# Attention and FFN layer on eight cores: softmax denominators with ones in four 32-column tiles

### What is the reference?

```python
def layer(x):                                  # x: [2048, 1024], 16 heads of 64
    h = layernorm(x)
    q, k, v = split(h @ w_qkv + b_qkv)
    q = q + (q @ a_q) @ b_q * 2.0              # per head, rank 16
    v = v + (v @ a_v) @ b_v * 2.0
    p = softmax(q @ k.T * 64 ** -0.5)          # per head, 2048 x 2048
    x = x + (p @ v) @ w_proj + b_proj
    h = layernorm(x)
    # bitlinear: rows rounded to 8 bits by their largest value, weights to -1, 0, 1 by the mean of |w|
    return x + bitlinear(silu(bitlinear(h, w_gate)) * bitlinear(h, w_up), w_down)
```

### What was edited?

The ones of a step were two matmuls on 64 columns of the array, one for each head. Now two steps are taken together: head `a` of step `o` goes to the 32 columns of tile `2a + o`, so four matmuls on 32 columns lie side by side, and bank 7 holds the even and the odd steps of each head in quadrants of their own. The values next to such ones (8 of the 16 steps) are written as four matmuls on 32 columns too. After VectorE has transposed both parts and added them, a small fp32 matmul with a constant matrix `quad` swaps the quadrants and adds them (`den_mm`, 16 columns, into bank 6), and the reciprocal reads it from PSUM. Bank 6 is therefore free for the next window after the reciprocal, and no longer after the copy of the values. The values of step 15 move from round 0 to round 1 of the next window, the work in bank 6 of batch 0 from round 1 to round 2. Apart from that, the rows of group two are worked on three FFN units later (`LN2_FF`).

```diff
@@ -84,6 +84,7 @@
 
 XT0_AT = {(31, 5): 0, (31, 6): 1}
 LN2_LAG = 6
+LN2_FF = 3
 FOLD_TILE = (3, 10)
 LAG = (1, 7)
 
@@ -198,6 +199,8 @@
     bqb = sb("bqb", [128, NP], BF16, L + 5696)
     col = sb("col", [128, 256], F32, L + 5760)
     pvs = sb("pvs", [128, 512], F32, L + 6784)
+    quad = sb("quad", [128, 2, 2, 32], F32, L + 8832)
+    dnx = sb("dnx", [128, 16], F32, L + 9344)
 
     used = [0]
 
@@ -224,7 +227,7 @@
         wst0 wst1 wst2 wst3 tq0 tq1 wsh0 wsh1 th0 th1 wha wp_in xr0 xr1 xr2 xr3 xr4 xr5 x2s0 x2s1 x2s2 x2s3 x2s4 x2s5 gs0 gs1 us0 us1
         ds0 ds1 ds2 ds3 rl_in0 rl_in1 xd0 xd1 y0 y1
         setup lodp fmm fold stat rstd xn tr xcp vmm vev qkm qke
-        sc ex den pvd pvc dlo dcp dad rec spr onm wred wsum wmean wtn
+        sc ex den pvd pvc dlo dcp dad dmm rec spr onm wred wsum wmean wtn
         pj bpa pres st2 rs2 xn2 qc xq xi xtr xt gsc
         gu si h hm hc hs hq htr hi dn out""".split()
     stack = contextlib.ExitStack()
@@ -573,7 +576,7 @@
                     hs(e, s, g - 1, 0)
                 for n in range(32):
                     if g + 1 < NG:
-                        ln2_act(e, s, g + 1, n, 6, 2)
+                        ln2_act(e, s, g + 1, n - LN2_FF * (g == 0), 6, 2)
                     fw, k = divmod(n, 4)
                     e.wait_ge(*at("gu", s, g, n))
                     if n < GT:
@@ -669,6 +672,9 @@
         mark(e.tensor_copy(eyeb[:], cst[:, 0:128]), "setup", "eye")
         mark(e.tensor_copy(lob[0:32, :, :], cst[0:32, 128:640].rearrange("p (a b) -> p a b", a=4)), "setup", "lob")
         mark(e.memset(oneb[:], 1.0), "setup", "oneb")
+        eye = cst[:, 0:128].rearrange("p (a b c) -> p a b c", a=2, b=2)
+        for b in range(2):
+            mark(e.tensor_tensor(quad[:, :, b, :], eye[:, :, b, :], eye[:, :, 1 - b, :], ALU.add), "setup", "quad", b)
         mark(e.memset(onef[:], 1.0), "setup", "onef")
         mark(e.tensor_copy(bqb[:], cst[:, 640:648]), "setup", "bqb")
         mark(e.tensor_copy(bqkc[:, 1, :], cst[:, 648:656]), "setup", "bk")
@@ -760,14 +766,18 @@
                     e.wait_ge(*at("onm", s, w - 1))
                 mark(e.transpose(dsb[:, 1, :], PS[:, 7, :]), "dcp", s, w)
 
-            def norm_rec(w):
-
-                x = dsb[:, 0, 0:512:32]
+            def norm_add(w):
+
                 e.wait_ge(*at("dlo", s, w))
                 e.wait_ge(*at("dcp", s, w))
-                mark(e.tensor_tensor(x, x, dsb[:, 1, 0:512:32], ALU.add), "dad", s, w)
-                e.wait_ge(*at("dad", s, w))
-                mark(e.reciprocal(x, x), "rec", s, w)
+                if w >= 1:
+                    e.wait_ge(*at("dmm", s, w - 1))
+                mark(e.tensor_tensor(dnx[:], dsb[:, 0, 0:512:32], dsb[:, 1, 0:512:32], ALU.add), "dad", s, w)
+
+            def norm_rec(w):
+
+                e.wait_ge(*at("dmm", s, w))
+                mark(e.reciprocal(dsb[:, 0, 0:512:32], PS[:, 6, 0:16]), "rec", s, w)
 
             def norm_spread(w):
 
@@ -833,6 +843,7 @@
                 j, qw = divmod(w, 4)
                 if w > 0:
                     den_hi(w - 1)
+                    norm_add(w - 1)
                     values(w - 1)
                     if s == 0 and w == TERN_W0:
                         wmean_sum()
@@ -863,6 +874,7 @@
                 for kt in (13, 15):
                     ln2_at(w, kt)
             den_hi(NWIN - 1)
+            norm_add(NWIN - 1)
             values(NWIN - 1)
             norm_rec(NWIN - 1)
             norm_spread(NWIN - 1)
@@ -892,7 +904,7 @@
                     mark(e.tensor_reduce(cl(c_hm + (g % 2) * 32 + k * 8 + fw), hk, AX.X, ALU.max,
                                          apply_absolute_value=True), "hm", s, g, n)
                     if g + 1 < NG:
-                        ln2_dve(e, s, g + 1, n, 6)
+                        ln2_dve(e, s, g + 1, n - LN2_FF * (g == 0), 6)
                     if fw == FW - 1:
                         hcols(e, s, g, k)
                     if s == 0 and g == 0 and n in HOST_AT:
@@ -1157,22 +1169,32 @@
                     elif s == 0 and w == TERN_W0:
                         e.wait_ge(*at("wmean", "m"))
                     else:
-                        e.wait_ge(*at("pvc", s, w - 1))
-                for a in range(2):
-                    m = e.matmul(PS[64 * a:64 * a + 64, 6, :], v_tm[:, kt, j * 128 + a * 64:j * 128 + a * 64 + 64],
-                                 ex_tile(n)[:, a, :], start=kt == 0, stop=kt == KT - 1)
+                        e.wait_ge(*at("rec", s, w - 1))
+                size = 32 if kt in (3, 4, 5, 6, 11, 12, 13, 14) else 64
+                for q in range(0, 128, size):
+                    m = e.matmul(PS[q:q + size, 6, :], v_tm[:, kt, j * 128 + q:j * 128 + q + size],
+                                 ex_tile(n)[:, q // 64, :], start=kt == 0, stop=kt == KT - 1)
                 if kt == KT - 1:
                     mark(m, "pvd", s, w)
 
             def ones(w, kts):
 
                 for kt in kts:
-                    e.wait_ge(*at("ex", s, w * KT + kt))
-                    for a in range(2):
-                        m = e.matmul(PS[64 * a:64 * a + 64, 7, :], oneb[:, 0:64], ex_tile(w * KT + kt)[:, a, :],
-                                     start=kt % 8 == 0, stop=kt % 8 == 7)
-                if kt % 8 == 7:
+                    for o in range(2):
+                        e.wait_ge(*at("ex", s, w * KT + kt + o))
+                        for a in range(2):
+                            q = 32 * (2 * a + o)
+                            m = e.matmul(PS[q:q + 32, 7, :], oneb[:, 0:32], ex_tile(w * KT + kt + o)[:, a, :],
+                                         start=kt % 8 == 0, stop=kt % 8 == 6)
+                if kt % 8 == 6:
                     mark(m, "den", s, w, kt // 8)
+
+            def den_mm(w):
+
+                e.wait_ge(*at("dad", s, w))
+                e.wait_ge(*at("pvc", s, w))
+                mark(e.matmul(PS[:, 6, 0:16], quad[:].rearrange("p a b c -> p (a b c)"), dnx[:], start=True, stop=True),
+                     "dmm", s, w)
 
             def scores(n):
                 w, kt = divmod(n, KT)
@@ -1241,14 +1263,16 @@
                     if w > 0:
                         pv(n - 3)
                         pv(n - 2)
-                        ones(w - 1, range(12, 15))
-                        pv(n - 1)
-                        ones(w - 1, range(15, 16))
+                        ones(w - 1, (12, 14))
                 elif c == 1:
+                    if w > 0:
+                        pv(n - 3)
                     qk_a(w, 1)
                     extra(w, 1)
+                    if w > 0:
+                        den_mm(w - 1)
+                elif c == 2:
                     bank6(w)
-                elif c == 2:
                     qk_a(w, 2)
                     pv(n - 4)
                     pv(n - 3)
@@ -1274,14 +1298,17 @@
                         else:
                             e.wait_ge(*at("dlo", s, w))
                     if c in (3, 4):
-                        ones(w, range(4 * c - 12, 4 * c - 8))
+                        ones(w, (4 * c - 12, 4 * c - 10))
                     elif c == 7:
-                        ones(w, range(8, 12))
+                        ones(w, (8, 10))
                     else:
                         qk_b(w, c)
                         extra(w, c)
+            pv(NST - 1)
             for x in range(NPA, NPJ):
                 proj(s, e, x, 4 + x % 4)
+                if x == NPA + 1:
+                    den_mm(NWIN - 1)
                 if x == NPA + 3:
                     rows_t(e, s, 0, 2, 2)
                 if x == NPJ - 1:
@@ -1360,7 +1387,7 @@
             else:
                 e.wait_ge(*at("pres", s, *divmod(x - 1, 2)))
         elif x == NPA + 2:
-            e.wait_ge(*at("pvc", s, NWIN - 1))
+            e.wait_ge(*at("rec", s, NWIN - 1))
         elif x == NPA + 3:
             e.wait_ge(*at("dcp", s, NWIN - 1))
         elif x >= NPA + 4 and x != NPJ and not NPJ < x < NPJ + 4:
```

### What does the profiler show before the change?

How to read it: one execution, slowest core, us unless ns; L and a number is a source line. 1 busy time by engine, 2 the same in 40 slices (tenths; PEclk the granted TensorE clock), 3 DMA queues, 4 the chain that set the end, 5 groups by cost and what they waited for, 6 DMA issues and landing times.

```text
span 2853.4 us, 49839 instructions; the slowest of 8 cores (2838.6 to 2853.4 us)
## 1 busy us (share of the span) xinstructions
PE 2709.4 (95%) x16917; PEld 1173.0 (41%) x16917; DVE 1515.1 (53%) x2588; ACT 1534.7 (54%) x1793; POOL 164.1 (6%) x178
## 2 busy tenths in 40 slices
PE   5999999988899999999999999999989999999998
PEld 2433333333344444444444333333334444444443
DVE  5577765656778637255543333333466572753641
ACT  2499988885444414134323999999833241431340
POOL 0000001012121000000000000000120200000000
PEclk9999999999999999999999999999999999999999
DMA  8466678775662333342550000000332333232223
GB/s 193 133 215 216 221 222 224 210 203 171 209 228 98 118 110 118 105 104 78 177 181 8 9 9 9 9 9 1 120 132 95 128 119 111 89 120 93 91 96 112
DMA packets 99917, 349.06 MB, mean 122 GB/s; under 512 B 10144, under 2 KB 14240, under 8 KB 85088
## 3 DMA queue, kind: packets, MB, share of 16 engines
q1 hardware_dynamic: 74944, 282.44, 30.3%
q0 software_dynamic: 24736, 63.45, 8.7%
HBM read 308.10 MB, written 50.33 MB: 126 GB/s over the span
## 4 chain that ended last, share of the span: by engine, by line
PE 85%; DVE 6%; DMA 4%; issue 3%; ACT 2%; DVEq 0%; POOL 0%; ACTq 0%; POOLq 0%; SPq 0%
PE ps_all L1305 29%; PE ps_all L1435 15%; PE ps_all L1162 8%; PE ps_all L1067 8%; PE ps_all L1172 7%; PE ps_all L1189 7%; PE ps_all L1080 3%; PE ps_all L1372 3%; PE ps_all L1409 2%; DVE dsb L761 1%; PE ps_all L1087 1%; DMA wv<-w_v 1%; DMA s_g<-wtq 1%; DMA s_u<-wtq 1%; ACT exps L563 1%
## 5 line engine op out<-in xcount | busy, mean ns | idle before, releaser
L563 ACT ACTIVATE exps<-ps_all 128x1024 bf16<-128x1024 f32 x1024 | 991.5, 1025 | 199.4 <-PE ps_all L1189 197.3
L1305 PE MATMUL ps_all<-gus,xi_fm 128*128 128x512 fp8e4 x4096 | 921.2, 380 | 14.2 <-DVE hbuf L887 14.2
L583 ACT ACTIVATE silu<-ps_all,col 128x512 f32<-128x512 f32 x256 | 176.5, 689 | 777.2 <-PE ps_all L1305 776.8
L1305 PEld LDWEIGHTS ps_all<-gus,xi_fm 128*128 128x128 bf16 x4096 | 392.5, 98 | 457.0 <-issue 21.9
L1435 PE MATMUL ps_all<-ds,hi_fm 128*128 128x512 fp8e4 x2048 | 453.2, 380 | 2.3 <-DVE hi_fm L1042 2.3
L1189 PE MATMUL ps_all<-qk 64*128 64x512 bf16 x2048 | 315.8, 385 | 13.7 <-ACT exps L563 11.4
L1162 PE MATMUL ps_all<-exps,v_tm 128*64 128x512 bf16 x2048 | 318.5, 391 | 0.9 <-DVE wp L710 0.9
L1435 PEld LDWEIGHTS ps_all<-ds,hi_fm 128*128 128x128 bf16 x2048 | 198.5, 98 | 234.5 <-issue 7.5
L1172 PE MATMUL ps_all<-exps,oneb 128*64 128x512 bf16 x2048 | 279.3, 383 | 4.7 <-ACT exps L563 1.4
L1067 PE MATMUL ps_all<-xn_fm,wqk 128*64 128x512 bf16 x1792 | 240.4, 389 | 39.6 <-DVE dsb L761 38.3
L887 DVE SCALAR_TENSOR_TENSOR hbuf<-ps_all,col,silu 128x512 bf16<-128x512 f32 x256 | 191.6, 748 | 98.1 <-ACT silu L583 96.4
(11 more groups left out here) (104 smaller groups left out, 1882.3 us busy)
## 6 DMA issues: line engine op xcount, KB each, us to landing
wst<-w_ffn SPq DMA_DIRECT2D x83, 1024.0 KB, 7.0
gus<-s_g SPq DMA_DIRECT2D x64, 512.0 KB, 4.1
gus<-s_u SPq DMA_DIRECT2D x64, 512.0 KB, 5.3
ds<-s_d SPq DMA_DIRECT2D x128, 256.0 KB, 2.7
xs<-x SPq DMA_DIRECT2D x32, 512.0 KB, 5.4
xr<-x SPq DMA_DIRECT2D x32, 512.0 KB, 4.6
s_x<-xr POOLq DMA_DIRECT2D x32, 512.0 KB, 4.4
rl<-s_x SPq DMA_DIRECT2D x32, 512.0 KB, 4.8
```

Source lines behind the costliest of these rows:

```text
L563: mark(e.activation(ex_tile(n), PS[:, 2 * (n % 3):2 * (n % 3) + 2, :], AF.Exp, scale=ASCALE), "ex", s, n)
L583: mark(e.activation(silu[:, n % 2, :], PS[:, 2 * (n % 2), :], AF.Silu, scale=cl(c_gs + (g % 2) * GT + k)), "si", s, g, n)
L1305: m = e.matmul(PS[:, 2 * (n % 2) + u, :], xi_fm[:, g % 2, cc, k * 128:(k + 1) * 128], gus[:, fw % 2, u, cc * 512:(cc + 1) * 512], start=cc ...
```

### What were the times without the change?

| | |
|---|---|
| median of 3 runs | 2856.49 us (2851.86 to 3248.65) |
| profiled execution | 2854.97 us, span of the slowest core 2853.4 us |
| span of the eight cores | 2838.6 to 2853.4 us |
| PE (TensorE matmul) busy | 2709.4 us, 95% |
| ACT (ScalarE) busy | 1534.7 us, 54% |
| DVE (VectorE) busy | 1515.1 us, 53% |
| values matmuls, L1162 | 2048, mean 391 ns |
| ones matmuls, L1172 | 2048, mean 383 ns |
| score matmuls, L1189 | 2048, mean 385 ns |
| exponentials, L563 | 1024, busy 991.5 us |

### What was expected?

With TensorE's work cut, ScalarE was to bound batch 1, and streamed FFN weights to limit batch 0. Terms 24 (batch 1) + 16 (batch 0) + 8 (FFN) = 48 us, from 2856 to 2808 us, range 2778 to 2838.

### Faster or slower?

New time over old: 0.9928, so faster.

| | before | after |
|---|---|---|
| median | 2855.78 us (4 runs) | 2834.24 us (4 runs) |
| ratio | | 0.9928, 95% interval 0.9913 to 0.9943 |
| span of the eight cores | 2838.6 to 2853.4 us | 2816.9 to 2831.8 us |
| values matmuls | 2048 | 3072 |
| ones matmuls, sum of busy time | 279.3 us | 175.8 us |

The kernel is 0.7% faster, about 21.5 us; the prediction had 48 us. Runs in which the clock of a die was disturbed, one on each side here, are left out of the ratio and of the comparisons further down. The next table splits the profiled executions into stages, each the mean of the eight cores, worked out from the starts of the exponentials and of the silu instructions in the traces (the first exponential of window 16 divides an attention in two; a group runs from its first silu to the first silu of the next).

What follows compares the result with a forecast made beforehand.

Steps and rivals of the forecast that it cites:

- 24 in the attention of batch 1: Batch 1: 24 us expected of at most 34 us, ScalarE's idle time, 6.3% of 532 us.
- the 16 us of batch 0's attention: Batch 0's attention: 16 us expected, mostly from the first half, despite more ScalarE idle time, since DMA streams FFN weights.
- the 8 us of the FFN: FFN: later rows of group two take away 8 us of the 14.2 us gate and up wait behind VectorE.
- Ones in four tiles: Attention rounds with ones: four tiles run side by side, removing eight pairs a window at 0.21 us, about 1.7 us.
- The fp32 matmul and its chain in batch 1: Attention: added matmul costs 0.5 us with tiling changes; reciprocal, spreading and q, k eviction come about 1 us later.
- ScalarE as the floor in batch 1: Batch 1 attention windows: TensorE falls to about 15 us, under ScalarE's 16 x 0.975 = 15.6 us, which becomes the bound.
- Batch 0, first half: First half of batch 0's attention: most of the 16 us expected there comes from it.
- Batch 0, second half: Batch 0: DMA streams FFN weights VectorE rounds in order; shorter windows cannot have them sooner; 16 us mostly from first half.
- Rows of group two later: FFN: later rows should cut part of the 14.2 us gate and up wait behind VectorE, by 8 us.
- The 32-column values: Attention: values in 32-column tiles cost nothing more and avoid a change of tiling.
- The strongest way to slower: Every attention window: bank 6 chain stalls TensorE 1.5 us more than saved, 96 us, 2950 us; slower given 0.03.

### Why was the prediction wrong?

The change was forecast to save 48 us (24 in the attention of batch 1, 16 in that of batch 0, 8 in the FFN) for 2808 us. It saved 21.5 us, for 2834.24 us. The median lies in the range of 2778 to 2838, but by luck: batch 1 gained 14 us more than forecast and hid part of what failed elsewhere. Two terms of the sum failed, the 16 us of batch 0's attention (0.4 us came) and the 8 us of the FFN (10.0 us were lost). **The main cause of the measured outcome: four ones matmuls on 32 columns do run side by side, which took 38 us out of the attention of batch 1, and the same saving came to nothing in batch 0. There the fold matmul (it works the low-rank factors into the weights, in the same PSUM bank 6) now stands behind a longer chain, and with it left out batch 0's attention was 26 us shorter (the kernel took 2807.25 us); VectorE waited longer for stores of FFN weights under a busy DMA; and the later rows of group two cost 11 us more in batch 0's first FFN group.**

1. **Ones in four tiles: right.** It was assumed that four matmuls on 32 columns run side by side as two on 64 do, and a removed pair was priced at 0.21 us, eight a window, 1.7 us. (The eight are two of four pairs in each of four rounds, and not four in each of three and a half, as was said; the sum is not touched.) With every ones matmul issued twice, so that TensorE has its old work with the new order, a window of batch 1 takes 16.86 us, against 15.22 us: 1.64 us come from the matmuls alone.

2. **The fp32 matmul and its chain in batch 1: right in kind, too dear.** It was priced at 0.5 us, and another 10 us of batch 1 were given to the q, k eviction (VectorE's copy of the projection out of PSUM) that comes about 1 us later. The matmul takes 0.30 us, new order and chain together 0.29 us a window (16.86 against 16.57 us before), and the wait of the round it joins fell from 0.51 to 0.16 us at the same time.

3. **ScalarE as the floor in batch 1: wrong number.** The forecast took 0.975 us for an exponential from a row of six without a gap, and said that no more than 34 us could be gained (6.3% of 532 us; the attention of batch 1 took 543.6 us). But those six ran at TensorE's pace, which was 1.95 us for two, and they showed no gap because the record of one lasts 1.02 us, longer than the distance of two, so that a little waiting hides in the overlap. Fed faster, ScalarE did 16 in 14.99 us, 0.937 us each, and even this row without a gap is not the floor, since more than half of the exponentials of batch 1 start 0.904 us after the one before. The Trainium skill, ScalarE: Activation LUTs, section What ACT_TABLE_LOAD costs, gives an activation with immediate operands 186 ns and 0.833 ns an element, and has back-to-back ones overlap by about 93 ns; for 1024 elements that is an estimate of 0.946 us. This trace is a little faster, 0.937 us over the row and 0.904 us from start to start, and the measurement decides. Batch 1 gained 38 us (to 505.8 us), where 24 were forecast.

4. **Batch 0, first half: a term that failed.** Windows 0 to 15 were to carry most of 16 us and gave 7.8. The forecast put the limits of batch 0 down to DMA and did not price the fold, though the diff moves it behind the reciprocal and into round 2, which has four projection matmul pairs and three of values already. A window went from 17.0 to 16.6 us where batch 1's went from 16.57 to 15.22. With the fold matmuls left out, windows 1 to 15 took 15.55 to 15.86 us and the first half 250.2 instead of 264.7 us. So the fold kept 14.5 us there. Its round takes 3.03 us, for ScalarE's 1.88, and 2.17 us without it; in its old place the fold had lengthened a round by 0.22 us at most (2.32 us for 2.10 in batch 1). And with every ones matmul issued twice, so that only the order is new, the first half of batch 0 took 18 us more than before (290.5 for 272.5) and that of batch 1 4 us more (269.0 for 264.8). That it is the place and not the fold as such is read from these, as no run moved the fold alone.

5. **Batch 0, second half: right cause, wrong sign.** That the streamed weights allow no more speed was said, but as a gain of little or nothing. It became a loss of 7.4 us (296.6 to 304.0). VectorE waited longer for the stores of rounded weights (25.8 us on the slowest core between 400 and 640 us, 21.8 before), TensorE waited behind VectorE (18.8 us, before 16.3), and after such waits its clock was low: 0.66 and 0.65 in the two stretches of 5 us at and after a wait of 5.1 us. With half of each weight load this half took 282.8 us. The fold is in this half too: without it the half took 292.4 us, less than before, while its slowest windows still took 20 to 21 us. So both limits work here, and why the waits for the stores grew (VectorE may reach them sooner) was not tried.

6. **Rows of group two later: wrong sign.** Forecast was -8 us, measured +11.1 in batch 0 and -1.1 in batch 1. The later rows were to take away part of the 14.2 us in which gate and up matmuls wait behind VectorE. The forecast did not see what stands behind the shifted work: in the sync engine's queue the load of the next row waits for the row before, and the gate and up loads of the FFN stand behind it. So the 12.5 us unit at the start of the group became 3.5 us, and one in the middle, where those loads came late, 12.8 us (means of the cores in batch 0, from silu to silu; a unit is one of the 32 of a group). With the rows back in their place group one took 151.7 us and the kernel 2824.63 us. With the rows late and their loads later in the queue as well, batch 1's group fell to 140.6 us, 8.6 us under before, where 8 us were forecast for both batches together; batch 0's stayed at 162.5 us, with 16 waits of TensorE behind VectorE, which rounds weights there too and waited 9.4 us for the later rows. Which of the two holds it up stays open.

7. **The 32-column values: right.** They were said to cost nothing and to spare a change of tiling. All values in 64-column tiles cost 0.27 us a window of batch 1 (15.49 us); each of the four changes that come back takes 0.11 us on TensorE, so part of them does not show in the window.

8. **The strongest way to slower** (the chain through bank 6 stalls TensorE in every window by 1.5 us more than is saved) did not come: in batch 1 the chain costs 0.3 us. In batch 0 it has the right place and a smaller size: with ones issued twice a window takes 18.2 us, 1.2 us over before.

The gains and losses by stage: -37.8 (attention of batch 1), -0.4 (attention of batch 0), +10.0 (both groups one) and +6 in the rest (batch 0's and 1's way from attention to the FFN among it, about 2 us each) make -22 us for the mean of the cores; the +6 stood in no term of the forecast; the medians differ by 21.5 us.

### What carries over to other kernels?

A gap-free row of instructions on one engine is not its floor as long as another engine keeps the same pace; look at the distance from start to start, in a stretch where the feeder is known to be ahead. A saving in a loop has to be priced for every kind of pass the loop makes: here 28 of the 64 windows carry one more user of the same bank, and moving it behind a longer chain ate their saving. Before work is shifted in time to fill a wait, follow each in-order queue (sync engine, VectorE) to see what stands behind it: 9 us of wait were removed in batch 0 and 20 us came back elsewhere.

### What did the runs show of the hardware?

- Four 128x32 matmuls of 512 columns run side by side, each with its own weight load and its own stream: eight of them pass in 0.54 us up to the scores, where eight of 64 columns took 0.96 us.
- A change of tiling from 64 to 32 columns costs about 0.11 us (0.55 against 0.44 us from the values to the ones).
- Exponentials of 1024 columns from PSUM to bf16 in SBUF follow each other in 0.904 us at the closest that is common, though the record of one lasts 1.02 us.
- After TensorE had waited 6.86 us for a load, the granted clock was 0.50, its lower level of 1.2 GHz, for the next 6 us. The timeline of the changed kernel on core 2 and its windows there (busy us of PE, PEld, DVE, ACT, POOL, then clock, DMA share, GB/s):

```profile
777.40 12.80 PE L1332 MATMUL ps_all<-gus,xi_fm 128*128 128x512 fp8e4 x45 [6.86 <-DMA gus<-s_u]
```

```profile
777.00:783.00 6.00, 5.60 (x14) 2.05 (x15) 0.00 (x0) 0.00 (x0) 0.00 (x0) 0.50 1.00 419
783.00:790.00 7.00, 7.00 (x33) 3.08 (x32) 1.82 (x3) 4.93 (x7) 0.00 (x0) 0.97 0.11 46
```

14 matmuls in 5.6 us are 0.40 us each, 33 in 7 us 0.21 us. This stall thus cost more than its own length.
